# Cross-attention and ternary FFN on one core: norms, turned planes and ternary chunks assigned and computed in another way

**Profile.** The page is one execution under the profiler, slowest core; times in us unless marked ns, Lnnn a source line. Parts: engine busy times, 40 slices in busy tenths (PEclk is TensorE's granted clock), DMA queues, the critical chain, the costliest instruction groups (busy, mean ns, idle before and its releaser), DMA issues.

```text
span 342.9 us, 7984 instructions
## 1 busy us (share of the span) xinstructions
PE 300.7 (88%) x2309; PEld 283.4 (83%) x2309; DVE 302.9 (88%) x714; ACT 262.1 (76%) x1052; POOL 258.8 (75%) x415
## 2 busy tenths in 40 slices
PE   7878879788989889799998898999988998879995
PEld 6866879788878889788898897888988997768894
DVE  3569997999999899999998999999999999756975
ACT  3867767777867889788888797888877886575862
POOL 4576687767998878888889788888987988453672
PEclk9999998999999999999999999999999998999999
DMA  6964382273333533333333635333338333510003
GB/s 190 361 217 107 57 237 66 61 185 62 62 63 62 64 62 63 62 64 62 65 63 61 125 62 63 62 63 62 64 62 124 63 62 66 91 31 2 1 0 124
DMA packets 82283, 29.36 MB, mean 86 GB/s; under 512 B 72512, under 2 KB 81728, under 8 KB 82240
## 3 DMA queue, kind: packets, MB, share of 16 engines
q1 hardware_dynamic: 81952, 28.85, 39.3%
q10 hardware_dynamic: 288, 0.00, 0.0%
HBM read 9.96 MB, written 1.05 MB: 32 GB/s over the span
## 4 chain that ended last, share of the span: by engine, by line
DVE 41%; issue 18%; PE 14%; ACT 10%; POOL 9%; DMA 7%; SPq 0%; POOLq 0%; ACTq 0%; DVEq 0%
DVE P L1139 11%; DVE nb L1122 5%; DMA Wvr<-P 4%; DVE kl L1116 3%; ACT Pr L630 3%; DVE wneg L1169 2%; DMA Wqr<-in_L_xattn_Wq 2%; DVE kn L1107 2%; DVE Ol L1084 2%; DVE qn L1100 2%; PE bS L1008 2%; ACT kh L623 2%; POOL P L456 2%; DVE xn L1079 1%; DVE wpos L1168 1%
## 5 line engine op out<-in xcount | busy, mean ns | idle before, releaser
L630 ACT ACTIVATE Pr<-bS,nb 128x256 f32<-128x256 f32 x128 | 59.6, 471 | 39.3 <-DVE nb L1122 39.1
L456 POOL TENSOR_SCALAR P<-Pr,rs 128x256 f16<-128x256 f32 x128 | 64.3, 502 | 24.9 <-DVE rs L1129 15.9
L1139 DVE SCALAR_TENSOR_TENSOR P<-Pr,rs,P 128x256 f16<-128x256 f32 x128 | 66.9, 562 | 0.0
L464 POOL TENSOR_SCALAR PTl<-Wvr 128x512 fp32r<-128x512 f16 x64 | 41.8, 653 | 17.8 <-DMA Wvr<-P 14.1
L1122 DVE TENSOR_REDUCE nb<-bS 128x2 f32<-128x512 f32 x64 | 43.4, 679 | 1.8 <-PE bS L775 1.8
L773 PE MATMUL bO<-PTh,ch 128*128 128x256 f32 x128 | 37.9, 296 | 5.9 <-DVE Ol L1084 3.5
L773 PE MATMUL bY<-WWh,Oh 128*128 128x256 f32 x128 | 37.8, 295 | 5.0 <-DVE xt L1174 3.6
L638 ACT ACTIVATE PTh<-Wvr 128x512 fp32r<-128x512 f16 x64 | 42.1, 658 | 0.0
L826 PE MATMUL bT<-ident,qn 128*128 128x128 f32 x128 | 20.8, 285 | 19.6 <-DVE qn L1100 19.5
L773 PE MATMUL bS<-kh,qh 128*128 128x256 f32 x128 | 36.8, 287 | 0.1
L514 POOL TENSOR_TENSOR rr<-sse,mhalf 128x4 f32<-128x4 f32 x32 | 34.7, 1083 | 2.7
(11 more groups left out here) (185 smaller groups left out, 1169.9 us busy)
## 6 DMA issues: line engine op xcount, KB each, us to landing
Wqr<-in_L_xattn_Wq SPq DMA_DIRECT2D x8, 256.0 KB, 5.7
Wor<-in_L_xattn_Wo SPq DMA_DIRECT2D x2, 1024.0 KB, 10.1
Wkr<-in_L_xattn_Wk SPq DMA_DIRECT2D x8, 128.0 KB, 3.2
Wvr<-in_L_xattn_Wv SPq DMA_DIRECT2D x2, 512.0 KB, 7.1
Wvr<-P SPq DMA_TRANSPOSE x64, 3.2
WvT<-in_L_ffn_W_fc SPq DMA_DIRECT2D x1, 1024.0 KB, 6.0
Wor<-in_L_ffn_W_proj SPq DMA_DIRECT2D x1, 1024.0 KB, 5.6
out<-xn SPq DMA_DIRECT2D x4, 256.0 KB, 2.2
```

Source lines behind the costliest of these rows:

```text
L456: last = gp.tensor_scalar(plane(u, 0, t), tile_p(u, t), rs[u][:, t:t + 1], UNIT, ALU.mult, ALU.mult)
L464: gp.tensor_scalar(PTl[u][:, :, :].rearrange(flat3), T16[u][:, KT * QT:2 * KT * QT, :].rearrange(flat3), 1.0, 1.0, ALU.mult, ALU.mult).the ...
L630: last = act.activation(Pr[u][:, t, :], bS[u][:, t * SKV:(t + 1) * SKV], ACT.Exp, bias=nb[u][:, t:t + 1], scale=1.0, accum_out=su[u][:, t: ...
L1139: last = dve.scalar_tensor_tensor(plane(u, 1, t), tile_p(u, t), rs4[u][:, t:t + 1], plane(u, 0, t), ALU.mult, ALU.subtract)
```

**Old kernel.**

- time, median of 3 runs: 346.46 us (345.93 to 346.47)
- profiled execution, its own time: 344.7 us
- its span: 342.9 us
- busy: PE, DVE: 300.7 us (88%), 302.9 us (88%)
- busy: ACT, POOL: 262.1 us (76%), 258.8 us (75%)
- chain that ended last, by engine: DVE 41%, issue 18%, PE 14%, ACT 10%, POOL 9%, DMA 7%
- mean granted TensorE clock: 0.989

**Computes.**

```python
# x: (4, 256, 256), ctx: (4, 256, 128), 16 heads of D = 128
x = x + _L0_xattn_ref(_layernorm(x, axis=-1), ctx_1024, Wq, Wk, Wv, Wo, gq, gk)
x = x + _L0_ffn_ref(_layernorm(x, axis=-1), W_fc, W_proj)
# cross-attention
q = rmsnorm((hidden_states @ Wq).reshape(B, Sq, H, D), gq)
k = rmsnorm((encoder_hidden_states @ Wk).reshape(B, Skv, H, D), gk)
v = (encoder_hidden_states @ Wv).reshape(B, Skv, H, D)
attn = jax.nn.softmax(jnp.einsum('bqhd,bkhd->bhqk', q, k) / np.sqrt(D), axis=-1)
out = jnp.einsum('bhqk,bkhd->bqhd', attn, v).reshape(B, Sq, H * D) @ Wo
# FFN: both weights made ternary, groups of 64; w1 (1024, 256), w2 (256, 1024)
wg = w.astype(jnp.bfloat16).reshape(-1, 64)
scale = jnp.clip(jnp.mean(jnp.abs(wg), axis=-1, keepdims=True), 1e-08, None)
q = jnp.clip(jnp.round(wg / scale), -1.0, 1.0)
w1_or_w2 = (q * scale).reshape(w.shape)
h = jnp.square(jax.nn.relu(x @ w1.T))
y = _rms_norm(h) @ w2.T
```

**Patch.** ScalarE writes `qn` and `kn` for the steps from 2 on, four 128x128 activations each, where VectorE wrote each with one 128x512 product. VectorE copies the high plane from `T16` into `PTh`, where ScalarE did. A ternary chunk is made by clamping each group to plus and minus its limit and comparing the chunk with what the clamp left; GpSimd then multiplies the two tiles in one product, where it did a subtraction and a product. `P16`, `T16`, `PTh` and `PTl` are laid out so that a tile of 256 keys is contiguous when it is written, and `attend` reads its tiles with a stride. Calls stand in another order in the loops of ScalarE, VectorE and GpSimd, and some layer norms, one `turn_x` call, the chunks and one transpose of weights are in other iterations.

```diff
-        wpos = [...]
-        wneg = [...]
+        lim = sb("lim", [P, 2 * CG])
+        big = [sb(f"big{i}", [P, CG, GROUP], bf16) for i in range(2)]
+        clamped = [sb(f"clamped{i}", [P, CG, GROUP], bf16) for i in range(2)]
-        PTh = [sb(f"PTh{u}", [P, KT, SQ], f32r) for u in range(2)]
+        PTh = [sb(f"PTh{u}", [P, QT * KT, P], f32r) for u in range(2)]   # PTl too
         def plane(u, part, t):
-            v = P16[u][:, :].rearrange("p (h k t c) -> p h k t c", h=2, k=KT, t=QT)
-            return v[:, part, :, t, :]
+            n = (part * QT + t) * SKV
+            return P16[u][:, n:n + SKV]
-        X_AT = {4: 2, 8: 3, 16: 4, 24: 5, 28: 6, 30: 7}
+        X_AT = {4: 2, 8: 3, 16: 4, 26: 5, 28: 6, 30: 7}
-        LN_AT = {2: (1, 2), 5: (2, 3), 6: (3, 4), 10: (0, 5), 18: (1, 6), 26: (2, 7)}
+        LN_AT = {2: (1, 2), 5: (2, 3), 9: (3, 4), 10: (0, 5), 18: (1, 6), 26: (2, 7)}
-        T_AT = {i: c for c, i in enumerate([4, 5, 6, 7, 10, 11, 12, 13, 14, 15, 18, 19, 20, 21, 22, 23])}
+        T_AT = {i: c for c, i in enumerate([5, 6, 7, 10, 11, 12, 13, 14, 15, 18, 19, 20, 21, 22, 23, 24])}
@@ GpSimd
             def ternary(c):
-                gp.tensor_tensor(wpos[p][:, :, :], wpos[p][:, :, :], wneg[p][:, :, :], ALU.subtract).then_inc(t_dif, 1)
-                gp.wait_ge(t_dif, c + 1)
-                gp.tensor_tensor(wt[:, CG * c:CG * (c + 1), :], wpos[p][:, :, :],
-                                 gsr[p][:, :].unsqueeze(2).broadcast_to([P, CG, GROUP]), ALU.mult).then_inc(t_done, 1)
+                gp.tensor_tensor(wt[:, CG * c:CG * (c + 1), :], big[p][:, :, :], clamped[p][:, :, :],
+                                 ALU.mult).then_inc(t_done, 1)
@@ GpSimd, the loop
                 if pair(i + 1):
                     split_p_hi(i + 1, 0)
+                if pair(i):
+                    home_p_lo(i, 1)
+                if pair(i + 1):
                     split_p_hi(i + 1, 1)
                 if i + 4 < PAIRS:
                     split_q_hi(i + 4)
-                if pair(i):
-                    home_p_lo(i, 1)
@@ ScalarE
-            def home_p_hi(n, u):
...
+            def q_norm(n):
+                act.wait_ge(r_done, n + 1)
+                act.wait_ge(qt_done, n)
+                for j in range(UT):
+                    last = act.activation(qn[:, j, :], bA[:, j * D:(j + 1) * D], ACT.Copy, scale=rr[:, j:j + 1])
+                last.then_inc(qn_done, 1)
+            def k_norm(n):      # the same with rk_done, kt_done, kn, bB, rr[:, UT + j]
...
@@ ScalarE, the loop
-                if pair(i - 1):
-                    home_p_hi(i - 1, 1)
                 if i in X_AT:
                     x_hi(X_AT[i])
                 if i + 2 in T_AT:
                     ternary(T_AT[i + 2])
+                if pair(i + 2):
+                    q_norm(i + 2)
                 exps(i + 1, 0)
+                if pair(i + 2):
+                    k_norm(i + 2)
                 if pair(i - 1):
                     o_hi(i - 1, 1)
-                exps(i + 1, 1)
                 if i == -1:
+                    exps(0, 1)
                     ww_hi(0)
                     ww_hi(1)
...
                     q_hi(i + 2)
                 if i == -1:
                     ww_hi(2)
+                else:
+                    exps(i + 1, 1)
...
-                if pair(i):
-                    home_p_hi(i, 0)
@@ TensorE
                 for k in range(KT):
+                    tiles = slice(k, QT * KT, KT)
+                    dst = bO[:, u * SQ:(u + 1) * SQ].rearrange("p (t q) -> p t q", t=QT)
-                    last = three(bO[:, u * SQ:(u + 1) * SQ], ch[:, KT * b + k, :], cl[:, KT * b + k, :],
-                                 PTh[u][:, k, :], PTl[u][:, k, :], k == 0, k == KT - 1)
+                    last = three(dst, ch[:, KT * b + k, :], cl[:, KT * b + k, :],
+                                 PTh[u][:, tiles, :], PTl[u][:, tiles, :], k == 0, k == KT - 1)
@@ VectorE
+            def home_p_hi(n, u):
+                dve.wait_ge(pt_land[u], 16 * (n + 1))
+                if n >= 1:
+                    dve.wait_ge(av_done[u], n)
+                dve.tensor_copy(PTh[u][:, :, :].rearrange(flat3),
+                                T16[u][:, 0:KT * QT, :].rearrange(flat3)).then_inc(pth_done[u], 1)
             def t_compare(c):
                 w2x = slot(c)
-                scale = gsr[c % 2][:, :].unsqueeze(2).broadcast_to([P, CG, GROUP])
                 dve.wait_ge(t_scr, c + 1)
-                dve.tensor_tensor(wpos[c % 2][:, :, :], w2x, scale, ALU.is_gt)
-                dve.scalar_tensor_tensor(wneg[c % 2][:, :, :], w2x, -1.0, scale, ALU.mult, ALU.is_gt).then_inc(t_pn, 1)
+                dve.tensor_scalar(lim[:, 0:CG], gsr[c % 2][:, :], 1.0, None, ALU.mult)
+                dve.tensor_scalar(lim[:, CG:2 * CG], gsr[c % 2][:, :], -1.0, None, ALU.mult).then_inc(t_lim, 1)
+                dve.wait_ge(t_lim, c + 1)
+                for g in range(CG):
+                    last = dve.tensor_scalar(clamped[c % 2][:, g, :], w2x[:, g, :], lim[:, g:g + 1], lim[:, CG + g:CG + g + 1],
+                                             ALU.min, ALU.max)
+                last.then_inc(t_clamp, 1)
+                dve.wait_ge(t_clamp, c + 1)
+                dve.tensor_tensor(big[c % 2][:, :, :], w2x, clamped[c % 2][:, :, :], ALU.not_equal).then_inc(t_pn, 1)
@@ VectorE, the loop
                 maxes(i + 1, 0)
-                if pair(i + 2):
-                    q_norm(i + 2)
+                if i - 1 in T_AT:
+                    t_compare(T_AT[i - 1])
+                if i in T_AT:
+                    t_scale(T_AT[i])
                 if i in X_AT:
                     x_lo(X_AT[i])
                 maxes(i + 1, 1)
...
-                if pair(i + 2):
-                    k_norm(i + 2)
                 recip(i + 1, 0)
-                if i - 1 in T_AT:
-                    t_compare(T_AT[i - 1])
-                if i in T_AT:
-                    t_scale(T_AT[i])
+                if pair(i):
+                    home_p_hi(i, 0)
+                rescale(i + 1, 0)
                 if pair(i - 1):
                     o_lo(i - 1, 1)
-                rescale(i + 1, 0)
-                recip(i + 1, 1)
...
                 if pair(i + 2):
                     q_lo(i + 2)
+                if pair(i):
+                    home_p_hi(i, 1)
+                recip(i + 1, 1)
+                split_p_lo(i + 1, 0)
                 rescale(i + 1, 1)
...
                 if pair(i + 2):
                     k_lo(i + 2)
-                split_p_lo(i + 1, 0)
+                split_p_lo(i + 1, 1)
                 if pair(i):
                     o_lo(i, 0)
-                split_p_lo(i + 1, 1)
...
```

More of the change, by code:

```diff
@@ L93, in xattn_ffn @@
         gsum = sb("gsum", [P, CG])
+        lim = sb("lim", [P, 2 * CG])
         gsr = [sb(f"gsr{i}", [P, CG], bf16) for i in range(2)]
-        wpos = [sb(f"wpos{i}", [P, CG, GROUP], bf16) for i in range(2)]
-        wneg = [sb(f"wneg{i}", [P, CG, GROUP], bf16) for i in range(2)]
+        big = [sb(f"big{i}", [P, CG, GROUP], bf16) for i in range(2)]
+        clamped = [sb(f"clamped{i}", [P, CG, GROUP], bf16) for i in range(2)]
         wt = Wor[:, 0:H // 2, :].rearrange(flat3).bitcast(bf16).rearrange("p (n k) -> p n k", k=GROUP)
@@ L122, in xattn_ffn @@
         P16 = [sb(f"P16{u}", [P, 2 * KT * QT * P], fp16) for u in range(2)]
-        PTh = [sb(f"PTh{u}", [P, KT, SQ], f32r) for u in range(2)]
-        PTl = [sb(f"PTl{u}", [P, KT, SQ], f32r) for u in range(2)]
+        PTh = [sb(f"PTh{u}", [P, QT * KT, P], f32r) for u in range(2)]
+        PTl = [sb(f"PTl{u}", [P, QT * KT, P], f32r) for u in range(2)]
         Oh = [sb(f"Oh{u}", [P, SQ], f32r) for u in range(2)]
@@ L129, in plane @@
         def plane(u, part, t):
-            v = P16[u][:, :].rearrange("p (h k t c) -> p h k t c", h=2, k=KT, t=QT)
-            return v[:, part, :, t, :]
-        def tile_p(u, t):
-            return Pr[u][:, t, :].rearrange("p (k c) -> p k c", k=KT)
+            n = (part * QT + t) * SKV
+            return P16[u][:, n:n + SKV]
         def kept(place, n):
@@ L210, in xattn_ffn @@
         t_pn = sem("t_pn")
-        t_dif = sem("t_dif")
+        t_lim = sem("t_lim")
+        t_clamp = sem("t_clamp")
         t_done = sem("t_done")
@@ L404, in _ @@
                     turn_w(0)
-                if i == 25:
+                if i == 26:
                     turn_w(1)
@@ L455, in split_p_hi @@
                 for t in range(QT):
-                    last = gp.tensor_scalar(plane(u, 0, t), tile_p(u, t), rs[u][:, t:t + 1], UNIT,
+                    last = gp.tensor_scalar(plane(u, 0, t), Pr[u][:, t, :], rs[u][:, t:t + 1], UNIT,
                                             ALU.mult, ALU.mult)
@@ L632, in exps @@
                 last.then_inc(exp_done[u], 1)
-            def home_p_hi(n, u):
[L635 to L639, removed]
+            def q_norm(n):
[5 more added lines that the diff above has]
+            def k_norm(n):
```

(34 more changed lines are left out.)

**Forecast.** VectorE was taken to set the loop's pace, with ScalarE becoming the second limit. Of 0.5 us likely saved in each of 30 steps, 0.33 us was kept, about 10 us, giving 336.5 us, range 326 to 350 us.

**After the run.** New time over old: 1.0415, so slower.

| | before | after |
|---|---|---|
| time, median | 346.19 us (344.79 to 346.47, 4 runs) | 360.22 us (359.88 to 360.77, 4 runs) |
| ratio after / before | | 1.0415, 95% interval 1.0382 to 1.0448 |
| span of the profiled execution | 342.9 us | 358.1 us |

A forecast was written before the change was run, and what follows sets the result against it.

The forecast's parts named there:

- That VectorE sets the pace in the kernel before: Loop, stretches at 150 and 210 us: VectorE busy 29.6 of 30 us, ScalarE 25.9, GpSimd 26.0.
- That VectorE gets 0 to 0.6 us shorter an iteration: VectorE, each step: loses two products of 678 ns, gains two 128x512 copies, estimated 0.4 us, at most about 0.68 us each.
- That ScalarE gets 0.5 to 1.0 us more an iteration: ScalarE, each step: loses two copies of 655 ns, gets eight activations, 1.8 us overlapping, 2.3 us at most.
- That a chunk costs VectorE the same as before: VectorE, ternary steps: 467 and 744 ns of comparisons go, about 1.1 us of small operations, comparison and waits come; counted nothing.
- the 10 us forecast as gain: Whole loop: of 0.5 us likely saved on VectorE in each of 30 steps, 0.33 us counted as kept.
- That ScalarE's extra work fits into the time that it waits: ScalarE, each step: the added work fits into the 1.1 us it waits for VectorE's row maxima.
- The way to a slower end: Loop: ScalarE delivers exponentials late, VectorE waits for turned planes; 0.3 us a step more, 356 us; chance of slower 0.23.

**Why the prediction was wrong.**

The prediction was 336.5 us, faster by 10 us, within 326 to 350 us; measured were 360.2 us, 14 us slower.

- **Main cause.** The change has two costs, and each by itself costs 12 us or more. The clamped chunks alone, put into the kernel before, took it from 344.9 to 357.3 us. The swap alone (both norms to ScalarE, the upper planes' copies to VectorE) took it from 344.5 to 372.4 us. All of the change but the clamps gave 358.3 us, so the rest of the change, the new order above all, recovers much of what the swap costs: with the chunk's two calls on VectorE back at their old place that kernel took 368.0 us. The two costs do not add up: taking the clamps out of the changed kernel gave back only 1.9 us. That the swap opens gaps on VectorE in which the longer chunk hides fits the iterations with a chunk (8.59 us with VectorE busy for 7.36, against 8.67 us with 8.49 with the clamps), but is argued and not shown, because VectorE waited up to 1.23 us for GpSimd's second product once the comparisons were back.

- **That VectorE sets the pace in the kernel before** was right for iterations with a chunk (8.19 us busy of 8.30). Without one it was busy for 7.28 of 8.03 us in the iteration measured, so there it was not full.

- **That VectorE gets 0 to 0.6 us shorter an iteration** by losing two norms and gaining two copies was about right: the copy took 430 ns, where 0.4 us was guessed, and in iterations without a chunk VectorE's busy time fell from 7.28 to 6.60 us in one and from 6.62 to 6.60 us in another.

- **That ScalarE gets 0.5 to 1.0 us more an iteration** was right too: four 128x128 activations take 1.0 us together, and in an iteration without a chunk its busy time rose from 6.83 to 7.68 us.

- **That a chunk costs VectorE the same as before** was the first step that failed: "four small clamps ... about 1.1 us, so I count nothing there". No row had the price of so small an operation. The clamping form took 1.86 us in the iteration measured, where the two comparisons had taken 1.11 us; with the sums behind them a chunk held VectorE for 2.45 us instead of 1.72. A clamp of 128x64 took 0.39 us on the mean and never under 0.29 us, about what the comparison of 128x256 behind them takes at its best (0.29 us). In that iteration the four clamps took 1.35 us together. With 0.78 us a chunk measured alone, in the kernel before, 16 chunks cost 12.4 us, more than the 10 us forecast as gain. The Trainium skill says this on the page "VectorE: DVE Perf Modes", in the section on the TRN2 errata: operations that read from SBUF pay a fixed cost for each instruction, so many small tiles pay it per tile. The trace agrees in this: a quarter of the columns did not make a clamp shorter than that comparison, though the two are not the same operation.

- **That ScalarE's extra work fits into the time that it waits** was the step that failed most: "because the query norm stands before the first exponentials and needs no maxima". It needs no maxima, but it needs GpSimd's power, and engines work through their lists in order, so the exponentials behind it wait too. Summing busy time per engine missed the ring, the chain of waits that comes back to its start one iteration later: power, query norm (1.0 us), first exponentials (0.9), key norm (1.0), `Oh` and `qh` (0.7), VectorE's `ql`, copy and second reciprocal (and beside them ScalarE's second exponentials), GpSimd's split, and the next power. In the changed kernel one iteration without a chunk took 8.7 us with no engine busy for more than 7.8. With the key norm alone back on VectorE the same iteration took 8.05 us, against 8.75 in the changed kernel and 8.03 before. It was the norms' time in that stretch of ScalarE's list that cost, not the wait for the power as such: with the query norm behind the exponentials these waited for VectorE's maxima instead, both norms still lay between them and `qh`, and the last three iterations without a chunk took 26.5 us, against 26.2 in the changed kernel. That kernel as a whole took 371.2 us; TensorE waited 38.4 us for `qn` in it, against 5.3 us, and ran at the lower granted clock behind four of these waits, which is a part of the loss.

- **The way to a slower end** that the prediction named, late exponentials from ScalarE with VectorE waiting in its own order, is what the swap does. It was priced at 0.3 us an iteration, 356 us; the loop lost 0.46 us in each of its 31 iterations on the mean (288.8 us instead of 274.5 from the first writing of the key's upper part `kh` to the last), of which the clamps have a part, and the tail another 0.9 us or so.

- **The layout** was not counted, and rightly: with the old layout of the planes put back the kernel took 361.0 us.

What stays open: the 14 us that the rest of the change recovers (372.4 to 358.3 us) are a difference of two runs, not a run of their own. The chunk's place on VectorE was worth 9.7 us with all else but the clamps changed (358.3 against 368.0 us); how the remainder divides between the other calls' new order and the layer norms' new steps was not run apart, nor was the query norm alone put back.

**What to carry to other kernels.**

Moving work to an engine that is idle for part of each iteration pays only if that idle time is free where the work is put. Ask what ends the wait, what stands behind the moved work in the new engine's list, and whether that feeds what the moved work waits for: then its full duration goes into the ring, however idle the engine is. Add up the ring as well as each engine's busy time, and count a small instruction by the measured distance between the starts of two of its kind, not by its columns. A waiting TensorE can cost more than the wait: look at its granted clock behind it.

**What the runs showed of the hardware.**

- The same operation of VectorE took twice as long and more in some iterations, and GpSimd was then at work on whole tiles. The second comparison of a chunk took 673 ns on the mean in the kernel before (410 to 836 ns), and 416 ns in the changed kernel with the comparisons put back (410 to 420 ns). In an iteration of the first GpSimd was copying a 128x512 tile beside it, and in one of the second it was computing a power of four columns. Three clamps of a chunk took about 0.30 us and one 0.73 us, in which a GpSimd product of 128x256 began. That GpSimd is the cause, and what in the chip would make them wait, no run here isolates.
- TensorE's granted clock fell behind a wait. In the changed kernel with the query norm behind the first exponentials it stood idle for 1.81 us, and behind its next matmuls the granted clock went from 1.00 to 0.50 (1.2 GHz); matmuls of 128x256 then started every 0.21 us, where they had every 0.12 us before the wait. The clock fell so behind four waits of 1.8 to 2.8 us in that run, and stayed at 1.00 behind two others, of 1.8 and 1.9 us.
- ScalarE's durations grow in a dense list though its pace doesn't: squares of 128x128 started every 0.25 us in both kernels, with 286 ns shown for each before and 359 ns after. The distance between starts is what such an operation cost here, and two of these durations are not to be compared.
